# A macaron block with routed experts on one core: table work over the turns of the shared network, padding in groups of eight rows, the experts' second bias on VectorE

## The diff under test

The tables of turns 0 and 1 go to turns 0 to 5, at most one long step in a turn, and the steps that scale the second weights by geglu_mult stand around them. The loads of the first experts' weights no longer wait for all tables. Padding in m1 is two scatters of whole groups of eight rows and one of single rows, with rows of tokens as filling in place of zeros. The bias fc2_b leaves TensorE: its 15 rows are loaded once in each experts part, broadcast to all partitions (128 x 3840 float32), on the queue of the blocks behind block 0; VectorE adds the expert's row and then scales. For this VectorE reads the experts' words into registers. Only the shared network's bias stays a product.

```
                     for c in range(1, NC):            # SyncE, routing
                         sp.wait_ge(s_xlo, min(c + 2, NC))
                         load_w1(c - 1)
-                        if c + 7 < E:
-                            load_w1(c + 7)
+                        if c == 5:
+                            sp.wait_ge(s_routed, 1)
+                            sp.wait_ge(s_pos, len(parts))
+                            sp.wait_ge(s_comb, len(halves))
+                        for e in range(3 * c - 7, min(3 * c - 4, E)):
+                            if c >= 5:
+                                load_w1(e)
...
-                        pool.wait_ge(s_ppos, 1)       # GpSimd, routing
-                        for e in range(E):
-                            send(ppos[:, e:e + 1], zero[:, :])
                     for n, (lo, hi) in enumerate(parts):
                         pool.wait_ge(s_pos, n + 1)
...
+                        if first and n == 1:
+                            pool.wait_ge(s_ppos, 1)
+                            for g in range(2):
+                                pool.indirect_dma_start(
+                                    out=xg_dram[:, :].rearrange("(g r) d -> g (r d)", r=GR),
+                                    out_offset=bass.IndirectOffsetOnAxis(ap=ppos[:, g:g + 1], axis=0),
+                                    in_=xg[:, 0:GR, :].rearrange("p i d -> p (i d)"), in_offset=None).then_inc(s_scat, 16)
+                            send(ppos[:, 2:3], xg[:, 0, :])
...
                     def positions():                  # VectorE, routing
                         count()
+                        place(0)
+
+                    def later():
                         if first:
                             pads()
-                        place(0)
-                        soften(1)
-                    turn(0, (positions, lambda: place(1), fold_low, lambda: place(2)))
-                    turn(1, (lambda: shares(1), blocks, words, fill))
-                    for c in range(2, NC):
+                        place(1)
+
+                    def rest():
+                        shares(1)
+                        place(2)
...
+                    long_step = (None, later, rest, blocks, fill, words, nothing, nothing)
+                    turn(0, (positions, nothing, fold_low, lambda: soften(1)))
+                    for c in range(1, NC):
                         n = E * KF // 10
-                        turn(c, [lambda q=q: fold(q * n, (q + 1) * n) for q in range(2 * (c - 3), 2 * (c - 2))] if c >= 3 else ())
+                        q = 2 * (c - 3)
+                        if c >= 3:
+                            turn(c, (lambda: fold(q * n, (q + 1) * n), long_step[c],
+                                     lambda: fold((q + 1) * n, (q + 2) * n)))
+                        else:
+                            turn(c, (nothing, long_step[c]))
...
                         sp.dma_start(xg[b % R][:, :], xg_dram[b * P:(b + 1) * P, :]).then_inc(s_in[b % R], 16)   # SyncE, experts
+                        if b == 0:
+                            sp.dma_start(b2[:, :], bcast(fc2_b.rearrange("e d -> (e d)"), 0, P)).then_inc(s_b2, 16)
...
-                    def scale(h, q):                  # VectorE, experts
+                    def scale(h, q, e):
                         b = U * h + q
+                        if isinstance(h, int) and b == 0:
+                            dve.wait_ge(s_b2, 16)
                         dve.wait_ge(s_y, b + 1)
                         dve.wait_ge(s_share, b + 1)
-                        dve.tensor_scalar(y[q % R][:, :], py[q % 2][:, :], share[q % R][:, 0:1], None,
+                        dve.tensor_tensor(yb[q % 2][:, :], py[q % 2][:, :], b2[:, bass.ds(e * D, D)],
+                                          ALU.add).then_inc(s_yb, 1)
+                        dve.wait_ge(s_yb, b + 1)
+                        dve.tensor_scalar(y[q % R][:, :], yb[q % 2][:, :], share[q % R][:, 0:1], None,
                                           ALU.mult).then_inc(s_ysb, 1)
...
                     def turn(h, first, last):
+                        words = [word_of(dve, h, 0)]
                         for q in range(U):
                             meta(h, q)
                             product(h, q)
+                            if q in (1, 6):
+                                words.append(word_of(dve, h, len(words)))
                             if not first or q >= 1:
-                                scale(*at(h, q, -1))
+                                scale(*at(h, q, -1), expert(dve, words, q - 1))
...
                         pe.wait_ge(s_a, b + 1)        # TensorE, experts
-                        after(pe, s_ysb, b - 1)
-                        pe.matmul(py[q % 2][:, :], ones3[:, :], bias[:, bass.ds(e * D + B2, D)], start=True, stop=False)
+                        after(pe, s_yb, b - 1)
                         for k in range(KF):
                             last = pe.matmul(py[q % 2][:, :], aT[q % 2][:, k, :],
                                              w2[:, bass.ds(e * (KF * D) + k * D, D)],
-                                             start=False, stop=k == KF - 1)
+                                             start=k == 0, stop=k == KF - 1)
```

More of the change, by code:

```diff
@@ L43 @@
 RW = D + 1 + E
+GR = 8
 GE = 32
 W1 = KD * 2 * F + 2 * KF
-NBIAS = E * D + D
-B2, BS2 = 0, E * D
 MIX_R, MIX_W, MIX_K, MIX_V, MIX_G = range(5)
@@ L110, in end_phase @@
             in_use.clear()
-        xg_dram = dram("xg_scratch", ((NB + E) * P, RW), FP32)
+        xg_dram = dram("xg_scratch", ((NB + 2 * GR + 1) * P, RW), FP32)
         x1_dram = dram("x1_scratch", (T, D), FP32)
         x2_dram = dram("x2_scratch", (T + P, D), FP32)
-        bias_dram = dram("bias_scratch", (3, NBIAS), BF16)
+        bias_dram = dram("bias_scratch", (3, D), BF16)
         sums_dram = [dram(f"sum{q}_scratch", (T + P, D), FP32) for q in range(2)]
@@ L133, in macaron_kernel @@
         gate = sb("gate", [P, KD, GE])
-        bias = sb("bias", [P, NBIAS], BF16)
+        bias = sb("bias", [P, D], BF16)
         zero = sb("zero", [P, RW])
@@ L204, in route @@
                 more += 2 * NB + TOPK * NT
-                unused, padp, within = (table(more + n * E, E) for n in range(3))
+                lane, mine, padp, limit, within = (table(more + n * 3 * E, 3, E) for n in range(5))
+                unused = table(more + 15 * E, 3)
                 xg = small("xg", [P, NT, RW])
@@ L242, in route @@
                 pos = small("pos", [P, TOPK, NT], I32)
-                ppos = small("ppos", [P, E], I32)
+                ppos = small("ppos", [P, 3], I32)
+                group_i = small("group_i", [P, E], I32)
+                group = small("group", [P, E])
                 if first:
-                    braw = w2[0:E + 1, raw:raw + D]
-                    bpart = w2[0:E + 1, raw + D:raw + D + 3 * D // 2].bitcast(BF16).rearrange("e (n d) -> e n d", n=3)
+                    braw = w2[0:1, raw:raw + D]
+                    bpart = w2[0:1, raw + D:raw + D + 3 * D // 2].bitcast(BF16).rearrange("e (n d) -> e n d", n=3)
                 x_v = x_src[0:T, :].rearrange("(i p) d -> p i d", p=P)
@@ L268, in _ @@
                         sp.dma_start(gate[:, :, 0:E], gate_wT.rearrange("(k p) e -> p k e", p=P)).then_inc(s_gate, 16)
-                        sp.dma_start(braw[0:E, :], fc2_b[:, :]).then_inc(s_braw, 16)
-                        sp.dma_start(braw[E:E + 1, :], s_fc2_b.rearrange("(o d) -> o d", o=1)).then_inc(s_braw, 16)
+                        sp.dma_start(braw[:, :], s_fc2_b.rearrange("(o d) -> o d", o=1)).then_inc(s_braw, 16)
                     load(2)
@@ L285, in _ @@
                         for n in range(3):
-                            sp.dma_start(bias_dram[n].rearrange("(e d) -> e d", d=D), bpart[:, n, :]).then_inc(s_bout, 16)
+                            sp.dma_start(bias_dram[n:n + 1, :], bpart[:, n, :]).then_inc(s_bout, 16)
                         sp.wait_ge(s_bout, 3 * 16)
@@ L295, in _ @@
                         sp.dma_start(w2_e[:, e], fc2_wT[e].rearrange("(k p) d -> p k d", p=P)).then_inc(s_w, 16)
-                    sp.wait_ge(s_routed, 2)
-                    sp.wait_ge(s_pos, len(parts))
-                    sp.wait_ge(s_comb, len(halves))
                     for c in range(1, NC):
@@ L356, in _ @@
                             if first:
-                                pool.iota(unused, pattern=[[P, E]], base=NB * P, channel_multiplier=1,
+                                pool.iota(unused[:, 0:2], pattern=[[P, 2]], base=NB * P // GR, channel_multiplier=1,
                                           allow_small_or_imprecise_dtypes=True).then_inc(s_iota, 1)
-                            pool.wait_ge(s_iota, 6 if first else 5)
+                                pool.iota(unused[:, 2:3], pattern=[[0, 1]], base=(NB + 2 * GR) * P, channel_multiplier=1,
+                                          allow_small_or_imprecise_dtypes=True).then_inc(s_iota, 1)
```

(64 more changed lines are left out.)

## The program it belongs to

```
x = x + 0.5 * ffn(layernorm(x));  x = x + attn(layernorm(x));  x = x + 0.5 * ffn(layernorm(x))
# x: 4096 tokens x 256, float32
def ffn(xt):                                  # E = 15 experts, 3 of them for each token
    scores = softmax(xt @ gate_w.T); topk_w, topk_idx = top_k(scores, 3)
    comb = (topk_w / sum(topk_w)) scattered to (T, E)
    h = xt @ fc1_w[e].T + fc1_b[e]            # 256 -> 2 * 256
    a = gelu(h[256:]) * h[:256] * geglu_mult[e]
    y = sum over e of comb[:, e] * (a @ fc2_w[e].T + fc2_b[e])
    ys = the same form with a shared network of width 512, for every token
    return y + ys
```

## Where the time went without the edit

| | |
|---|---|
| Time, median of 3 runs | 1585.59 us (1584.14 to 1585.66) |
| The profiled execution's own time | 1585.11 us |
| Its span in the trace | 1583.2 us |
| TensorE products, busy | 1395.1 us (88%) |
| VectorE busy | 853.4 us (54%) |
| ScalarE busy | 831.4 us (53%) |
| GpSimd busy | 911.8 us (58%) |
| Mean granted TensorE clock, of full speed | 0.944 |

### Its profile

How to read it: one execution, slowest core, us unless ns; L and a number is a source line. 1 busy time by engine, 2 the same in 40 slices (tenths; PEclk the granted TensorE clock), 3 DMA queues, 4 the chain that set the end, 5 groups by cost and what they waited for, 6 DMA issues and landing times. The chain is left out here.

```text
span 1583.2 us, 29250 instructions
## 1 busy us (share of the span) xinstructions
PE 1395.1 (88%) x8822; PEld 1106.3 (70%) x8823; DVE 853.4 (54%) x2082; ACT 831.4 (53%) x1770; POOL 911.8 (58%) x753
## 2 busy tenths in 40 slices
PE   5889979999999658899999997377997999999992
PEld 3668879999999623454445544256886999999992
DVE  6855423333333236898999989378452333333331
ACT  6424346666666435555555554273342666666661
POOL 3477745555555435697788877217772455555552
PEclk9999989999999868999999999589998999999996
DMA  9455745555555531001211000416555455555556
GB/s 303 142 196 183 241 106 93 90 91 91 92 89 92 94 102 29 25 17 64 67 63 58 14 28 27 135 53 219 198 184 166 84 90 90 92 88 91 86 85 116
DMA packets 140475, 165.15 MB, mean 104 GB/s; under 512 B 20227, under 2 KB 124995, under 8 KB 139811
## 3 DMA queue, kind: packets, MB, share of 16 engines
q0 software_dynamic: 42192, 61.14, 22.3%
q1 hardware_dynamic: 89750, 94.57, 19.7%
q10 hardware_dynamic: 8448, 8.39, 1.5%
HBM read 88.38 MB, written 84.80 MB: 109 GB/s over the span
## 5 line engine op out<-in xcount | busy, mean ns | idle before, releaser
L955 PE MATMUL m_eph<-m_exT,m_ew1s 128*128 128x128 f32 x3520 | 432.6, 276 | 0.0
L955 PEld LDWEIGHTS m_eph<-m_exT,m_ew1s 128*128 128x128 f32 x3520 | 414.1, 193 | 0.5 <-issue 0.3
L917 DVE SCALAR_TENSOR_TENSOR m_eaT<-m_eph,m_ew1s,m_ege 128x128 f32<-128x128 f32 x440 | 134.0, 346 | 411.1 <-ACT m_ege L883 411.1
L849 POOL DMA_INDIRECT sum_scratch<-m_ey,m_esidx x110 | 170.9, 1554 | 167.4 <-DVE m_esidx L908 157.9
L883 ACT ACTIVATE m_ege<-m_eph,m_ew1s 128x128 f32<-128x128 f32 x440 | 137.9, 364 | 218.7 <-PE m_eph L955 218.7
L362 POOL DMA_INDIRECT xg_scratch<-m_xg,m_pos x192 | 200.4, 1044 | 77.2 <-issue 58.2
L868 ACT ACTIVATE m_ew1s<-m_w 128x1028 f32 x220 | 233.1, 1060 | 21.3 <-PEq L171 10.0
L966 PE MATMUL m_epy<-m_w,m_eaT 128*128 x880 | 226.6, 380 | 0.0
L736 PE MATMUL m_ph<-m_xTs,m_ws1s 128*128 128x512 f32 x768 | 182.1, 394 | 11.8 <-DVE m_aT L539 11.8
L1207 POOL TENSOR_TENSOR t_P<-t_S,t_rT 128x512 f32<-128x512 f32 x128 | 161.7, 1281 | 45.6 <-DVE t_S L1307 41.2
L736 PEld LDWEIGHTS m_ph<-m_xTs,m_ws1s 128*128 128x128 f32 x768 | 143.3, 189 | 44.1 <-DVE m_xTs L527 9.2
(11 more groups left out here) (197 smaller groups left out, 1953.0 us busy)
## 6 DMA issues: line engine op xcount, KB each, us to landing
m_exg<-xg_scratch SPq DMA_DIRECT2D x220, 136.0 KB, 2.3
m_w<-in_fc_wT SPq DMA_DIRECT2D x30, 512.0 KB
t_part<-sum_scratch SPq DMA_DIRECT2D x16, 512.0 KB, 5.5
m_w<-in_fc_wT SPq DMA_DIRECT2D x30, 256.0 KB, 6.4
m_xg<-in_x SPq DMA_DIRECT2D x8, 512.0 KB, 7.3
sum_scratch<-m_xr ACTq DMA_DIRECT2D x8, 512.0 KB, 5.0
x_scratch<-t_x SPq DMA_DIRECT2D x8, 512.0 KB, 2.9
t_xr<-x_scratch SPq DMA_DIRECT2D x8, 512.0 KB, 3.9
```

Of the source, the lines that this page charges most:

```text
L849: pool.indirect_dma_start(out=sums[b % 2][:, :], out_offset=bass.IndirectOffsetOnAxis(ap=sidx[b % R][:, 0:1], axis=0), in_=y[b % R][:, :], ...
L917: last = dve.scalar_tensor_tensor(aT[q % 2][:, f, :], ph[q % 2][:, f, :], w1s[q % R][:, b1 + f:b1 + f + 1], ge[q % 2][:, f, :], ALU.add, A ...
L955: last = pe.matmul(ph[q % 2][:, f, :], w1s[q % R][:, k * 2 * F + f * P:k * 2 * F + (f + 1) * P], xT[q % 2][:, k, :], start=k == 0, stop=k ...
```

## A guess before measuring

The prediction took TensorE, with no idle time in the experts' loop, as the bound there, so time is the sum of what it issues. Its terms were -24 + 13 - 10 - 2 = -23 us, giving 1563 us, range 1549 to 1580.

## Measured

Change in run time: -0.56%.

The kernel takes 1575.99 us (median of 6 runs, 1573.24 to 1580.07) against 1585.59 us: the ratio is 0.9944, 95% interval 0.9928 to 0.9961, a gain of 9.6 us.

The account below looks back on a forecast made before the run.

Parts of the forecast that it names:

- the term for the tables: Routing phase, turns with the tables: spreading them should return about 5 us of TensorE's idle time in each phase, 10 in all.
- the small one for the scatter: Padding scatter: loses twelve issues of 1.27 us, but ends only about 2 us after other work, so 2 us gained.
- The bias product: Experts' loop on TensorE: it holds the array for 0.11 us a block; dropping it in 220 blocks gives about 24 us.
- The load of the bias rows: Start of each experts phase: 1.97 MB ahead of block 1 on its queue delays it about 6.5 us, 13 us lost.
- The strongest way to a slower kernel: Broadcast load at a third of the rate or worse: each phase waits some 25 us for block 1, about 1590 us.

## Looking back

### Why the prediction was wrong

The prediction was 1563 us, a gain of 23; the gain is 9.6. The direction was right. Of its four terms the two of the bias held, the term for the tables had the wrong sign, and the small one for the scatter can't be seen.

- **Main cause: the spread tables.** The prediction expected that spreading VectorE's work on the tables over more turns of the shared network returns 5 us in each phase. It argued from TensorE's idle time in the turns with the tables and from VectorE's busy share of 80% and more there. The step that failed is that it took this work as evenly movable, without asking where in a turn VectorE has time. The change put each long table step behind a step of VectorE that waits until TensorE has done the second product of the turn before. In turn 3 of m1 VectorE idled 5.44 us first, and then the long step held back the result for which TensorE waited. In the changed kernel the turn behind a long step began 1.4 to 4.2 us late (0.1 in turn 2 of m2). By the starts of ScalarE's gelu, from the first to the last, the network's 8 turns went from 143.4 to 145.6 us in m1 and from 142.1 to 142.0 in m2. With the long steps moved ahead of that wait, and nothing else changed, they take 131.3 us in each phase, and the kernel took 1547.4 us in place of 1576.0. Tables and padding alone, in the kernel before, took 1589.5 us against 1584.1, where a gain of 12 was forecast for the two together. So the idle time was there to be had, more than twice what was forecast, and the place of the steps lost it. Part of the loss is clock: between the two places 19.4 us are idle time of TensorE, and 5.6 us are slower products behind the gaps.
- **The bias product: right.** Dropping it was to give 0.11 us in each of 220 blocks, 24 us, by the distance of two starts and not by the duration of its row. A block went from 2.98 to 2.87 us. VectorE's additional pass is off the path, as predicted.
- **The load of the bias rows: right, a little smaller.** Forecast were 13 us lost, 6.5 in each phase, because block 1 stands behind 1.97 MB on the same queue; the first products come 5.3 and 4.9 us later by the trace. The forecast took 307 GB/s as the rate of the busiest stretch, but the trace before shows 372 GB/s between 70 and 80 us, which would have given 5.3 us. With the load issued behind five blocks in place of one, the kernel took 1567.3 us, 8.7 less than the changed kernel. The bias as a whole, both terms, gained 12.9 us alone in the kernel before, where the two terms were forecast as 11.
- **The shorter scatter: no visible gain.** 2 us were forecast in m1. GpSimd's last scatter came at 188.0 in place of 205.0, but the late turns moved the end of TensorE's last products from 202.2 to 206.0, and the first load of the experts came 2.3 us later, at 210.4. Only the time between the last product and that load shrank, from 5.9 to 4.5 us. No run changed the padding by itself.
- **The strongest way to a slower kernel: didn't happen.** It was a broadcast load at a third of the rate, with 25 us of waiting in each phase and 1590 us. The load landed 6.9 to 7.5 us after its issue. (With its own terms, -24 + 50 - 10 - 2, the prediction would have had to say 1600 us there.) The loss came from the tables, for which the prediction had no way to a loss.

The rows on which the tables' term rested showed the cost of the old place only. The trace before also had what was needed for the new one. Two of its rows are VectorE's waits ahead of the place in a turn where the change puts the long steps, in turns 1 and 2 of m1. They are for `a_low`, the step that needs the second product of the turn before:

```profile
75.74 0.69 DVE L532 TENSOR_TENSOR m_aTs<-m_aT,m_aTs 128x512 fp32r<-128x512 f32 x1 [4.43 <-ACT m_aTs L639]
76.35 1.95 DVE L478 TENSOR_TENSOR m_w<-m_iota_b,m_endb 128x1725 f32<-128x1725 f32 x1
...
102.32 0.69 DVE L532 TENSOR_TENSOR m_aTs<-m_aT,m_aTs 128x512 fp32r<-128x512 f32 x1 [7.79 <-ACT m_aTs L639]
```

Behind the wait a new step of the network follows every 2.72 us. The second row is the table of the blocks' experts, which stood in this place even before the change: it ran behind a wait of 4.43 us, and turn 2 began 5.33 us after the step before it in place of 2.72. A long step of 4 us behind that wait had to be late, and the change put four more of them there.

### What to carry to other kernels

Before work is moved into an engine's idle time, find which wait makes that idle time and put the work ahead of the instruction that waits; an engine that takes its instructions in order, as VectorE does here, can't use a gap with work that stands behind the wait. Read the room of a place from the timeline (the engine's next result that another engine needs, minus the end of its last wait), not from the busy share of a window. A large load that is needed late goes behind the small ones that are needed first: here that place alone was worth 8.7 us.

### What the runs showed of the hardware

The same gap on TensorE was followed by a lower clock in one execution and not in another. The Trainium skill's page "TensorE: Matmul & The Clock Gate" has the two levels, 1.2 and 2.4 GHz, in the table of its section "Part 1: The HAM clock gate (the "warmup" mystery)". The traces agree: the changed kernel's granted clock is 1.00 of full speed from 176 to 192 us and 0.50 from 210 to 220, when its products had ended at 206. Before the last second product of m1, TensorE idles 2.95 to 2.96 us in both kernels. Behind that gap, from 200 to 203 us, the changed kernel ran mostly at the lower level (bounds, length, busy time of PE, PEld, DVE, ACT and POOL, PEclk, DMA share, GB/s; PEclk is the granted clock as a share of full speed):

```profile
196.00:200.00 4.00, 1.96 (x13) 1.95 (x13) 1.89 (x3) 0.96 (x2) 0.00 (x0) 0.87 0.54 136
200.00:203.00 3.00, 3.00 (x18) 2.88 (x17) 0.00 (x0) 0.00 (x0) 0.00 (x0) 0.60 0.00 0
203.00:206.00 3.00, 2.96 (x25) 2.70 (x23) 0.00 (x0) 0.01 (x1) 0.00 (x0) 1.00 0.00 0
```

and the kernel before, which starts the same products at 195.81, stayed at the upper one:

```profile
196.00:200.00 4.00, 4.00 (x35) 3.91 (x35) 0.00 (x0) 0.00 (x0) 2.97 (x4) 1.00 0.30 111
```

The first 12 products took 2.20 us there, and 1.67 before the change; the whole second product took 7.9 and 6.4 us.

The gaps behind the long table steps show the same. The table of the blocks' experts, in turn 3 of m1, left TensorE idle 2.37 us in the changed kernel and 2.35 us in the kernel with tables and padding alone. These are the windows behind the gap, the changed kernel's first:

```profile
120.00:125.00 5.00, 4.37 (x13) 3.52 (x14) 3.35 (x7) 0.63 (x1) 3.78 (x5) 0.66 0.85 265
...
123.00:127.00 4.00, 3.57 (x16) 2.97 (x17) 3.15 (x7) 1.15 (x2) 3.08 (x4) 1.00 0.77 225
```

Turn 4 began after 6.87 us with the lower clock and after 5.36 with the full one. So a gap costs its own length and sometimes 1.5 us more behind it. Three kernels have the same table steps in the same places (the changed one, the one with the bias rows behind five blocks, the one with tables and padding alone), and TensorE idles 20.1 to 20.2 us in front of the shared network's first products in each; yet the 768 products were busy for 184.7, 187.9 and 189.6 us. With the long steps moved ahead, which leaves 0.8 us of these gaps, they took 179.1 us.

The changed kernel's six runs spread over 6.8 us where six runs of the kernel before spread over 1.6 and eleven later ones over 3.8. The gaps in the turns don't explain this: with the long steps moved ahead four runs spread over 7.7 us. The mean granted clock goes with the time (0.940 in the fastest run of the changed kernel and 0.936 in the two slowest; 0.947 and 0.939 with the steps moved ahead), but no run isolated what lowers it.
